# Two table sets of ScalarE loaded by hand in each round, and the skip term in state 7

**Trace summary.** How to read it: one execution, slowest core, us unless ns; L and a number is a source line. 1 busy time by engine, 2 the same in 40 slices (tenths; PEclk the granted TensorE clock), 3 DMA queues, 4 the chain that set the end, 5 groups by cost and what they waited for, 6 DMA issues and landing times. The chain is left out here.

```text
span 13835.6 us, 146291 instructions
## 1 busy us (share of the span) xinstructions
PE 12055.8 (87%) x32806; PEld 6064.4 (44%) x32806; DVE 11568.3 (84%) x11680; ACT 8595.0 (62%) x14977; POOL 10146.5 (73%) x3268
## 2 busy tenths in 40 slices
PE   7888888889898888888888888888888888876788
PEld 3444444444444444444444444444444444444566
DVE  6999988889999988889999988899999888855222
ACT  5666666666666666666666666666666666731222
POOL 6888888888888888878888888888888888820000
PEclk9999999999999999999999999999999999987899
DMA  2111111111111111111111111111111111100000
GB/s 55 39 39 40 45 42 40 42 41 47 38 39 40 47 39 43 42 40 42 39 40 40 46 40 42 39 50 38 40 39 42 47 39 43 39 16 0 17 7 7
DMA packets 406979, 522.86 MB, mean 38 GB/s; under 512 B 85408, under 2 KB 387392, under 8 KB 406224
## 3 DMA queue, kind: packets, MB, share of 16 engines
q1 hardware_dynamic: 406224, 515.88, 12.7%
HBM read 468.51 MB, written 47.21 MB: 37 GB/s over the span
## 5 line engine op out<-in xcount | busy, mean ns | idle before, releaser
L553 POOL TENSOR_TENSOR dbx<-du,b_wide 128x1536 f32<-128x1536 f32 x2048 | 7029.9, 3445 | 940.1 <-DVE hs L968 929.3
L887 ACT ACTIVATE a_bank<-delta,decay 128x384 f32<-128x384 f32 x8192 | 4643.5, 582 | 3454.1 <-DVE hs L968 3342.6
L590 PE MATMUL y_bank<-hc,ident 128*128 128x512 f32 x12288 | 5959.0, 623 | 0.0
L968 DVE TENSOR_TENSOR_SCAN hs<-a_bank,carry,dbx 128x384 f32<-128x384 f32 x4096 | 3840.3, 998 | 422.6 <-ACT a_bank L887 422.1
L968 DVE TENSOR_TENSOR_SCAN hs<-a_bank,dbx 128x384 f32<-128x384 f32 x4096 | 3595.8, 937 | 437.1 <-ACT a_bank L887 394.5
L923 DVE TENSOR_TENSOR hc<-hs,c_bank 128x1536 f32<-128x1536 f32 x2048 | 3553.5, 1735 | 317.8 <-PE c_bank L581 312.7
L590 PEld LDWEIGHTS y_bank<-hc,ident 128*128 128x128 f32 x12288 | 2384.0, 199 | 2437.6 <-issue 2435.4
L609 PE MATMUL prep_bank<-X,w_in 128*128 (+1 forms) x4144 | 1552.2, 512 | 454.1 <-ACT xin L754 417.8
L641 PE MATMUL prep_bank<-xin,tap_diag 128*128 128x384 f32 x4160 | 1483.2, 500 | 28.0 <-ACT xin L754 28.0
L581 PE MATMUL c_bank<-bc_parts,pick 112*128 112x384 bf16 x2048 | 694.2, 339 | 907.4 <-DVE hc L923 903.9
L609 PEld LDWEIGHTS prep_bank<-X,w_in 128*128 128x128 f32 x4144 | 789.5, 197 | 1272.5 <-ACT xin L754 623.8
(11 more groups left out here) (164 smaller groups left out, 10065.1 us busy)
## 6 DMA issues: line engine op xcount, KB each, us to landing
b_wide<-b_scratch SPq DMA_DIRECT2D x2052, 192.0 KB, 3.0
fwd_scratch<-fo SPq DMA_DIRECT2D x64, 384.0 KB, 3.4
fwd_in<-fwd_scratch SPq DMA_DIRECT2D x64, 384.0 KB, 4.0
res_scratch<-fo SPq DMA_DIRECT2D x32, 384.0 KB, 3.5
res_in<-res_scratch SPq DMA_DIRECT2D x32, 384.0 KB, 4.4
w_in<-in_L_conv_in_proj SPq DMA_DIRECT2D x9, 1024.0 KB, 5.6
raw_tokens<-in_x SPq DMA_DIRECT2D x48, 128.0 KB, 2.1
out_tokens<-acc SPq DMA_DIRECT2D x16, 384.0 KB, 2.5
```

What stands on the lines that cost most here:

```text
L553: nc.gpsimd.tensor_tensor(dbx_buffer(cur, s), du[:, cur.half], wide(b_wide[:, s % SLOTS, :]), ALU.mult).then_inc(dbx_ready.sem, 1)
L590: last = nc.tensor.matmul(y_bank[:, c:c + 512], ident[:, :], flat[:, c:c + 512], start=(s == 0), stop=(s == DS - 1))
L887: nc.scalar.activation(a_bank[n % 2][:, 0:HALF], delta[:, cur.half, c, :], ACT.Exp, scale=decay[:, cur.back, c, s:s + 1]).then_inc(a_ready ...
L968: nc.vector.tensor_tensor_scan(hs[:, s % 2, c, :], a_bank[n % 2][:, 0:HALF], dbx_buffer(cur, s)[:, c, :], 0.0 if cur.half == 0 else carry[ ...
```

**Old kernel.**

| what | value |
|---|---|
| time of the profiled execution | 13837.88 us |
| its span | 13835.6 us |
| TensorE busy | 12055.8 us (87%) |
| VectorE busy | 11568.3 us (84%) |
| GpSimd busy | 10146.5 us (73%) |
| ScalarE busy | 8595.0 us (62%) |
| table loads ahead of L887 / L816 / L859 / L861 | 130 / 129 / 64 / 64 |
| mean of one table load | 1283 ns |
| skip product L600 in one round | 2.76 us |

**Task.**

```python
def _mamba_dir(x, ip, cw, cb, xp, dw, db, alog, dpar, op):
    xz = x @ ip
    xin, z = jnp.split(xz, 2, axis=-1)
    conv = lax.conv_general_dilated(...)            # 4 taps, per channel
    xc = jax.nn.silu(jnp.swapaxes(conv, 1, 2) + cb)
    dbl = xc @ xp
    dt, Bm, Cm = (dbl[..., :DTR], dbl[..., DTR:DTR + DS], dbl[..., DTR + DS:])
    delta = jax.nn.softplus(dt @ dw + db)
    A = -jnp.exp(alog)
    y = _selective_scan(xc, delta, Bm, Cm, A, dpar)
    return y * jax.nn.silu(z) @ op
# scan: h = exp(delta*A)*h + (delta*x)*B ; y = sum over 16 states of h*C, plus xc*Dpar
# after a forward and a backward pass: layernorm(fwd + bwd)
```

**Patch.** Two explicit loads of a table set are added to each round of ScalarE: the set with Ln and Exp in state 4, the one with Exp and Tanh in state 15, each behind the first decay of its state. The same stands in the start and, for state 4, in the end. TensorE's product of the skip term goes from state 1 to state 7, the preparation of its diagonal on GpSimd (once a stage) from state 6 to state 13; waits that count y_added follow PE_SKIP.

```diff
-PE_SKIP, PE_LOW = 1, 4
+PE_SKIP, PE_LOW = 7, 4
...
+ACT_LN_SET, ACT_TANH_SET = 4, 15
...
-POOL_TAPS, POOL_SKIP, POOL_ROWS = 9, 6, 9
+POOL_TAPS, POOL_SKIP, POOL_ROWS = 9, 13, 9
...
+            def tables(s):
+                if s == ACT_LN_SET:
+                    nc.scalar.preload_act_table_set("natural_log_exp_and_others")
+                if s == ACT_TANH_SET:
+                    nc.scalar.preload_act_table_set("exp_and_others")
+
             def start(c0, c1):
                 make_decay(c0)
                 for s in range(DS):
                     convolve(s, c0)
+                tables(ACT_TANH_SET)
                 for s in range(DS):
+                    tables(s)
                     prepare(s, c0)
...
                             if s == 0 and nxt.first:
                                 make_decay(nxt)
+                            tables(s)
                             prepare(s, nxt)
                             gate(s, cur)
                             convolve(s, nn)
...
                 for s in range(DS):
+                    tables(s)
                     close(s, ch)
```

**Effect.** Change in run time: -3.6%.

The kernel with the change takes 13341.08 us (median of 4 runs, 13338.42 to 13344.63) against 13836.84 us before: 495.8 us less, a ratio of 0.9641 (95% interval 0.9625 to 0.9658).

The account below looks back on a forecast made before the run. The prediction took VectorE to bound the scan stages, losing time where ScalarE or TensorE comes late. Its terms summed as 13,836 - 270 (table loads) - 150 (skip term) = 13,416 us, forecast as 13,420 us, between 13,270 and 13,620.

Parts of the forecast that it names:

- the two waits named as the source of the gain: VectorE waiting for ScalarE's table loads in states 9 and 10 (270 us) and for TensorE in state 3 (150 us).
- the two caps on it: Limits on the loads' gain: GpSimd's chain in backward rounds, TensorE's back-to-back work from state 10 in forward rounds.
- The loads stand exposed in states 9 and 10 and vanish from there: States 9 and 10: all loads delay VectorE; removal takes off up to 2.56 us forward, 5.12 backward; 270 us in all.
- The two loads that remain would cost next to nothing in states 4 and 15: ScalarE, states 4 and 15: the first load hides, the second stands ahead of a TensorE wait and costs 0.2 us.
- The gain is capped by GpSimd in backward rounds: GpSimd, nearly gapless until dbx of state 15: caps the gain at 2.3 us (first sequence half), some 3.8 (second).
- The gain is capped by TensorE in forward rounds: TensorE, back to back from state 10's last x projection, which starts only about 1.3 us earlier, limiting the gain.
- The skip term gives 150 us, because TensorE then enters states 8 to 15 later: State 3's 1.67 us wait goes, but TensorE enters states 8 to 15 later: 1.2 us a round, 150 us.
- The two terms add up: Whole kernel: the table loads' 270 us and the skip term's 150 us both come off 13,836 us, giving 13,416.

**Why the prediction was right, and where its sizes were off.**

The main cause of the 495.8 us is that VectorE no longer waits for two other engines: with the table loads alone changed the kernel took 13535.5 us (302 less), with the skip term alone moved 13565.3 us (272 less), both together 13341.1 us. The direction, the range (13,270 to 13,620 us) and the two waits named as the source of the gain held; one of the two caps on it and the size of the skip term did not, and the forecast of 13,420 us was 79 us too high.

- The loads stand exposed in states 9 and 10 and vanish from there. Held: the waits of 3.38 and 2.75 us in a backward round became 0.60 us and none. The forecast gave this part 270 us, and it measured 302. That the two are so near is in part luck: 72 of the 302 us came in state 3, nearly all of it because TensorE's y product in state 1 ran less long at the lower clock, for which the prediction had no term. What the loads gave in the later states is the other 230 us, 40 less than foreseen. So it is with the rounds: backward ones were foreseen at 3.05 us (the mean of 2.3 and 3.8) and gained 3.0, some 0.5 of it in state 3; forward ones were put at 1.2 and gained 1.5, some 0.7 of it in state 3. The number of loads alone, with each in its old place, gave 168 us, nothing of it in forward stages; the place gave the rest, about half of it in state 3 as well.
- The two loads that remain would cost next to nothing in states 4 and 15. In the trace of the kernel after, the load of state 15 holds up the z copies behind it, and TensorE waits 46.4 us for them in all, but the scans of VectorE right after it start without a wait. No run took it away by itself, so this was seen and not measured.
- The gain is capped by GpSimd in backward rounds. Held: its idle time between the first softplus add and the last dbx is gone, VectorE's wait for dbx rose from 39.3 to 233.5 us, and with three quarters of one add of the softplus left out (2.6 us less for GpSimd in each round) the kernel took another 211 us less (13130.2 us).
- The gain is capped by TensorE in forward rounds. This step failed. With GpSimd's add shortened a forward stage took 1396.0 us instead of 1417.2; with three quarters of the skip product taken from TensorE it took 1419.0 us, no less. In forward rounds, too, GpSimd came last: in those of the kernel with the change VectorE waits 112 us for dbx and 21 us for the widened C. A chain of TensorE without gaps was taken for the limit, though it was not the one that ended last.
- The skip term gives 150 us, because TensorE then enters states 8 to 15 later. This was the term that was mis-sized: alone it measured 272 us, and 194 us on top of the table loads. Two things were wrong in it. One was the size of the wait in state 3: it was read from one round, 1.67 us, and the rounds of the other kinds have up to 2.8 us; the sum over the kernel is 258 us, or 2.0 a round. The other was the loss in states 8 to 15: with the skip product shortened in state 7 the time stayed at 13339.5 us, so it costs nothing there: TensorE is later in state 9, but VectorE would wait there for ScalarE or GpSimd anyway.
- The two terms add up. Not quite: the sum of the single gains is 574 us, the two together give 496. The table loads already take 72 us of the wait in state 3 that the skip move removes, as TensorE's y product in state 1 runs less long at the lower clock (4.39 us in the mean instead of 4.92).

The prediction did not speak of the clock at all. The skip product in state 1 stood right behind a place where TensorE idles for about 4 us in every round and is then, in most rounds, granted the half clock, so what stands behind it is late by the product and by the slow stretch. In state 7 TensorE idles 1.9 us a round ahead of its work, and the product ran at full clock there in every round (2.76 us).

**What to carry to other kernels.**

Count the functions of ScalarE by table set over a whole round, and put one load by hand in a state where the engine has time, instead of leaving it at the first function that needs it: taking away two loads gave 2.6 us a round here, moving the two others 1.5 us in forward rounds. The Trainium skill, in "ScalarE: Activation LUTs", section "Table sets: the hidden batching unit", says that Ln and then Exp need one load, since one set has both. The trace before shows a load ahead of each of the two, 64 times each, so the automatic loads did not share that set; loaded by hand, one load served both.

Size a wait from its sum over the kernel and from one round of each kind, not from the first round that is opened. And once a bottleneck is relieved, test the next one by shortening work: an engine without a gap may still be only the second to bind.

**What the runs showed of the hardware.**

A table load takes 1283 ns, and a pair of them in VectorE's way cost 2.6 us a round (168 us over 64 backward rounds), so about 1.3 us each. The Trainium skill, "ScalarE: Activation LUTs", section "What ACT_TABLE_LOAD costs", has 1283 ns and a drain of about 1380 ns on top, 2.66 us for a switch. The first figure is that of the trace; the drain doesn't show in this kernel, where taking away two loads gave hardly more than their own 2.57 us and where the load at 5050.49 us starts 0.01 us behind the copy before it, with the Ln 0.02 us behind the load.

After 3.8 us of idle time TensorE's granted clock was 0.50, and the same six products took 5.33 us instead of 2.74. Not after each such pause: in the kernel with both changes the six took 2.74 us in 11 of the 128 rounds. Over the scan part the lower clock was granted for 1150 us before, for 768 us with the table loads alone moved and for 867 us with both changes. Most of what the loads gave back there is not in state 1 but in state 10, where TensorE had waited for ScalarE's x copies behind the table loads:

```profile
5060.35 2.93 PE L609 MATMUL prep_bank<-X,w_in 128*128 x4 [3.63 <-ACT xin L754]
```

These four products take 1.56 us where they stand after shorter pauses. Stretches of the lower clock that began between the widening of C in states 9 and 10 make up 263 us before; with the table loads alone moved there are none.
